# Values and first projections around the end of a windowed attention: projections of the next turn moved ahead of the output projection, value copies tied to the blocks of queries that read their places

## The chip, the cores and the metric

The program runs on one core of one Trainium2 chip. The metric is the device time of one execution in microseconds (us). Three executions of the kernel before took 1873.70, 1876.35 and 1876.93 us; the median is 1876.35.

## What is computed

Two residual layers over 4096 tokens of 256 channels. Layer 0 adds a diagonal state space branch and a windowed transformer of two inner layers; layer 1 adds a recurrence with decay and a product with pooling. The change lies in the windowed transformer alone. Its inner layer, for batch 2 of 2048 places:

```python
def _layer(x, wqkv, qs, ksc, wo, lg, lb, w1, b1, w2, b2):
    h = shift_token(x)                     # second half of the channels one place later
    q, k, v = jnp.split(h @ wqkv, 3, axis=-1)
    q, k, v = (to_heads(q), to_heads(k), to_heads(v))      # 8 heads of 64
    q = l2norm(q) * qs
    k = l2norm(k) * ksc
    q, k = rotary_xpos(q, k)
    o = local_attention(q, k, v)           # windows of 128; each sees itself and the one before
    x = x + o.reshape(b, n, INNER) @ wo
    h = shift_token(x)
    h = (h - h.mean(-1)) / jnp.sqrt(h.var(-1) + 1e-05) * lg + lb
    a, g = jnp.split(h @ w1 + b1, 2, axis=-1)
    return x + (a * jax.nn.gelu(g, approximate=False)) @ w2 + b2
```

## The kernel before

The windowed transformer is `stage_windows`. Channels lie on partitions, places along the free axis. A **turn** handles one chunk of 512 places in one inner layer: 8 chunks and 2 layers make 16 turns (`TURNS`). The turns are loops on each of the engines, and inside a turn each engine has its own order, written out by hand; engines meet only at semaphores. `now(engine, signal, turn, k)` waits until the k-th event of that turn has come, `earlier` waits for an event of the turn before.

A turn n has these stages. TensorE works through them in this order:

- **Attention of turn n** (`attend`). The 4 windows by 4 pairs of heads are 16 units; unit u is window u // 4. For each: scores (`scores`, two units at a time, banks 0 to 3 in turns), VectorE masks them and finds the top (`mask_and_top`), ScalarE takes the exponential and its sum (`softmax`), VectorE inverts the sum, GpSimd scales the probabilities (`norm_probs`), TensorE transposes them (`turn_probs`, banks 4 and 5 in turns), VectorE copies even units and ScalarE odd ones out of PSUM (`copy_turned`), and TensorE weighs the values with them (`weigh_values`, banks 6 and 7). Window w reads places w and w + 1 of the tile `V`. When a window's 4 units are through, ScalarE and VectorE write its output as two bf16 parts into `oT` (`copy_output`, `split_output`).
- **Values of turn n + 1** (`values(n + 1, w)`, w = 0 to 3): 6 products into bank 2 + w. A float32 operand is kept as two bf16 parts, and a product of two such operands is three matmuls (`product_of_parts`, L98 to L100). ScalarE copies bank 2 + w into place 1 + w of `V` (`values`, L1895). Place 0 is the last one of the turn before, copied by GpSimd once the attention is over (`carry`, signal `carried`); all four copies of ScalarE waited for it.
- **Projection out of turn n** (`project_out`): 24 products from `oT` into banks 7 and 6. VectorE adds the residual and forms the sum for the mean (`middle`).
- **Projections of turn n + 1** (`project(n + 1, j)`, j = 0 to 7: queries and keys): 6 products each, bank 2 + j % 4. The first four wait until their bank's values are in `V` (`v_ready`). ScalarE copies each out twice (`copies(j)`: scaled into `raw`, L1911, and squared into `raw2`, L1912), and SP exchanges the halves of `raw` by four DMAs for each group of two (`exchange_halves`).
- **Mean and variance** of turn n (L1503, L1507): between them VectorE centres (L1783, L1785), ScalarE squares (L1967), VectorE adds the squares (`sum_squares`, L1790). After the variance ScalarE takes logarithm and exponential (`norm_scale`, L1971 and L1973), VectorE scales (`scale_centred`, L1795), ScalarE rounds into the high part of `normed` (`split_normed`, L1978), VectorE writes the low part (L1801).
- **Sums of squares and spread norms** of turn n + 1 (`sum_squares`, L1408; `spread_norms`, L1419), each in two halves. The first half's sum writes bank 1, where the variance was, so it waits for the first `rs_ready` (the logarithm). ScalarE's `norms` (L1918, L1921) lies between a sum and its spread. VectorE turns queries and keys by position: `with_cosines`, `with_sines`, `rotate`, `scale_unit` for four groups.
- **Feed forward of turn n** (`feed_forward`), with the second half's sum and spread and the first scores of turn n + 1 among its products.

So two turns overlap in every engine, and the order of the projections among mean, variance and the sums decides what fills TensorE's time while another engine works. In a line of the trace `oT` as input of L98 to L100 is the projection out or, as `normed` is a part of it, the feed forward; `layer_parts,shifted` is `values`; `shifted,layer_parts` is `project`; `norm_work` holds the probabilities in the attention and the centred and squared channels after it.

## Time and profile before

| | |
|---|---|
| median of three runs | 1876.35 us |
| the profiled execution's own time | 1875.68 us |
| its span, first to last instruction | 1873.7 us |
| busy TensorE, VectorE, ScalarE, GpSimd | 1658.7, 1271.6, 1106.4, 587.6 us |
| transposition of probabilities L1453 | 1024 matmuls, 156.4 us |
| copy of values L1895, ScalarE | 64, mean 598 ns |
| copies of projections L1911 and L1912, ScalarE | some 680 and 590 ns |

A row of the timeline gives start, duration, engine, line and operation, what it writes and reads, how many were merged, and in brackets how long the engine had been idle and who released it. The duration of a matmul runs to its modelled end, so in a dense row the next one starts before it: 512 bf16 columns take 0.38 us each and start 0.22 us apart. Idle time on an engine that is not the bottleneck costs nothing.

### The profile page before, as it was taken

How to read it: one execution, taken by the hardware profiler on the slowest of the kernel's cores; microseconds unless marked ns; L12 is line 12 of the kernel's file. 1: busy time of each engine (PE TensorE's matmuls, PEld its weight loads, DVE VectorE, ACT ScalarE, POOL GpSimd, SP SyncE). 2: the span in 40 equal slices, each digit the busy share in tenths (PEclk: the TensorE clock that was granted, in tenths of full speed). 3: DMA queues.
4: the chain of work that ended last, by engine and by line, in shares of the span. 5: the costliest groups of instructions: out<-in, count | busy, mean ns of one | idle time of the engine just before them, and what ended most of it. 6: DMA issues, size and time to landing. Idle time of an engine off the chain costs nothing. (4 is left out here: it accounts for less than half of the span.)

```text
span 1873.7 us, 35034 instructions
## 1 busy us (share of the span) xinstructions
PE 1658.7 (89%) x11012; PEld 886.3 (47%) x11128; DVE 1271.6 (68%) x2814; ACT 1106.4 (59%) x2406; POOL 587.6 (31%) x791
## 2 busy tenths in 40 slices
PE   3669999958999999999999999999999999767996
PEld 3534444425445455454554545545445454334665
DVE  7744545355967769678686686866968768428986
ACT  4724343336766667666676676756766667417773
POOL 1437575603314134142341422413324133210000
PEclk9889999979999999999999999999999999879998
DMA  3741313141221302213132231121311201052110
GB/s 104 193 131 52 103 51 97 58 102 22 57 45 22 67 20 47 45 22 67 22 80 57 75 68 23 44 45 22 67 36 31 55 20 38 1 119 54 53 39 34
DMA packets 77302, 107.13 MB, mean 57 GB/s; under 512 B 10856, under 2 KB 52920, under 8 KB 76984
## 3 DMA queue, kind: packets, MB, share of 16 engines
q1 hardware_dynamic: 75064, 102.16, 21.5%
q0 software_dynamic: 2176, 4.19, 1.4%
q8 instruction: 32, 0.52, 0.1%
q14 instruction: 30, 0.25, 0.0%
HBM read 57.70 MB, written 14.90 MB: 39 GB/s over the span
## 5 line engine op out<-in xcount | busy, mean ns | idle before, releaser
L2049 POOL TENSOR_SCALAR norm_work<-norm_work,inv_sums 128x256 f32<-128x256 f32 x512 | 257.4, 515 | 230.6 <-DVE inv_sums L1740 229.8
L1943 ACT ACTIVATE norm_work<-masked,neg_top 128x256 f32<-128x256 f32 x512 | 255.0, 499 | 90.3 <-DVE neg_top L1732 81.7
L2057 POOL TENSOR_TENSOR wide<-hidden,wide 128x512 bf16<-128x512 f32 x80 | 108.4, 1355 | 569.3 <-ACT wide L1984 569.3
L1732 DVE CUSTOM_DVE_ANT_0 masked<-banks,mask 128x256 f32<-128x256 f32 x496 | 188.2, 419 | 19.8 <-PE banks L1435 12.1
L1453 PE MATMUL banks<-ident,norm_work 128*128 128x128 f32 x1024 | 156.4, 282 | 41.7 <-ACT wide L1950 21.9
L100 PE MATMUL banks<-oT,layer_parts 128*128 128x512 bf16 x448 | 170.4, 380 | 0.8
L99 PE MATMUL banks<-oT,layer_parts 128*128 128x512 bf16 x432 | 164.4, 381 | 4.8 <-issue 2.4
L98 PE MATMUL banks<-oT,layer_parts 128*128 128x512 bf16 x417 | 159.2, 382 | 4.8 <-DVE oT L1801 4.4
L1453 PEld LDWEIGHTS banks<-ident,norm_work 128*128 128x128 f32 x1024 | 110.3, 141 | 96.3 <-POOL norm_work L2049 46.4
L1469 PE MATMUL banks<-wide,V 128*64 128x128 f32 x2048 | 143.4, 280 | 0.0
L1469 PEld LDWEIGHTS banks<-wide,V 128*64 128x64 f32 x2048 | 108.9, 136 | 27.7 <-issue 25.0
L1435 PE MATMUL banks<-kT,q_hat 64*64 64x192 f32 x2048 | 113.8, 338 | 6.3 <-DVE kT L1682 6.3
L1076 POOL TENSOR_TENSOR hankel<-hg,hankel 128x512 bf16<-128x512 f32 x64 | 77.1, 1206 | 96.8 <-ACT hankel L1008 96.8
L1746 DVE COPY wide<-banks 128x512 f32<-128x512 f32 x128 | 87.4, 683 | 18.5 <-PE banks L1469 18.0
L100 PE MATMUL banks<-shifted,layer_parts 128*128 128x512 bf16 x255 | 97.0, 380 | 0.8
L98 PE MATMUL banks<-shifted,layer_parts 128*128 128x512 bf16 x256 | 97.3, 380 | 0.1
L1943 ACT ACTIVATION_READ_ACCUMULATOR norm_work<-masked,neg_top 128x1 f32 x512 | 96.2, 188 | 0.0
L1658 DVE TENSOR_TENSOR with_cos<-raw,rope 128x1024 f32<-128x1024 f32 x64 | 92.4, 1443 | 4.5 <-ACT raw L1911 4.5
L1895 ACT ACTIVATE V<-banks 128x512 f32<-128x512 f32 x64 | 35.0, 598 | 95.7 <-PE banks L100 95.2
L99 PE MATMUL banks<-shifted,layer_parts 128*128 128x512 bf16 x241 | 91.5, 379 | 0.0
L1751 DVE TENSOR_TENSOR oT<-banks,oT 128x512 bf16<-128x512 f32 x64 | 43.5, 680 | 70.6 <-ACT oT L1954 70.6
L1950 ACT ACTIVATE wide<-banks 128x512 f32<-128x512 f32 x128 | 74.2, 579 | 26.9 <-PE banks L1453 26.6
(334 smaller groups left out, 3634.0 us busy)
## 6 DMA issues: line engine op xcount, KB each, us to landing
halves_swapped<-raw SPq DMA_DIRECT2D x256, 128.0 KB, 2.3
rope<-in_rope SPq DMA_DIRECT2D x64, 256.0 KB, 4.6
late<-in_weights SPq DMA_DIRECT2D x16, 523.0 KB, 5.2
next_layer<-late SPq DMA_DIRECT2D x16, 261.5 KB, 3.8
tk_x<-in_x SPq DMA_DIRECT2D x8, 512.0 KB, 4.3
layer_parts<-lags SPq DMA_DIRECT2D x8, 512.0 KB, 7.8
gate_branch<-ACC SPq DMA_DIRECT2D x8, 512.0 KB, 3.1
x_rows<-in_x SPq DMA_DIRECT2D x8, 512.0 KB, 4.3
```

What stands on the lines that cost most here:

```text
L98: nc.tensor.matmul(out, w(HI), x(HI), start=start, stop=False)
L99: nc.tensor.matmul(out, w(LO), x(HI), start=False, stop=False)
L100: return nc.tensor.matmul(out, w(HI), x(LO), start=False, stop=stop)
L1435: last = mm(ps[queries, score_bank(d, e), i * 2 * WINDOW + keys.start:i * 2 * WINDOW + keys.stop], q_hat[rows, p, w * P + queries.start:w ...
L1453: last = turn_over(ps[:, 4 + u % 2, at:at + P], probs[:, u % (DEEP + 1), e, b * P:(b + 1) * P], m["ident"][:, :])
L1469: last = mm(ps[e * HEAD:(e + 1) * HEAD, 6 + w % 2, p * P:(p + 1) * P], V[:, w + b, h * HEAD:(h + 1) * HEAD], probsT[:, u % DEEP, e, b, :], ...
L1658: v.tensor_tensor(with_cos[:, slots(g), :], raw[:, slots(g), :], table(2 * (g % 2)), ALU.mult)\
L1732: v.tensor_tensor_reduce(masked(u, e), ps[:, bank, at:at + 2 * WINDOW], mask_first[:, :] if first and w == 0 else mask[:, :], 1.0, -MASKED ...
L1746: v.tensor_copy(probsT_flat[:, u % DEEP, :], ps[:, 4 + u % 2, :]).then_inc(pt_even.sem, 1)
L1943: f(probs[:, u % (DEEP + 1), e, :], masked(u, e), ACT.Exp, scale=-1.0, bias=neg_top[:, u % DEEP, e:e + 1], accum_out=sums[:, w, h:h + 1]). ...
L2049: g.tensor_scalar(probs[:, u % (DEEP + 1), e, :], probs[:, u % (DEEP + 1), e, :], inv_sums[:, w, 2 * p + e:2 * p + e + 1], 1.0, ALU.mult, ...
L2057: g.tensor_tensor(hh[:, LO, j, :], hidden[:, j % 2, :], hh[:, HI, j, :], ALU.subtract)\
```

## The change

On TensorE, `values(n + 1, 0)` is put ahead of the transposition of unit 13, and waits for the masks of 14 units only; `values(n + 1, 1)` is put ahead of the weighing of unit 13. Projections 0 and 1 of the next turn stand ahead of the projection out, projection 2 ahead of the mean, projections 3, 4 and 5 between mean and variance, and nothing between variance and the first sum of squares; projections 6 and 7 follow it, both ahead of the spread norms. On ScalarE a copy of values waits until the units that read its place are through, and only the last one for `carried`; two copies stand ahead of the last copy of the attention's output, one behind it, and the last one ahead of copy 2 of the projections. The square, the norm's scale and the high part's rounding shift by one among the copies. On VectorE the cosines of group 0 stand at the head of `middle`, and in the feed forward's preparation the sines of both groups and the cosines of group 1 are taken in another order, the wait for `carried` later.

```diff
@@ TensorE, attend
                     if d < UNITS // 2:
                         scores(n, d)
+                    if next_made is not None and d == UNITS // 2:
+                        now(pe, s_masked, n, 4 * (UNITS // 2 - 1))
+                        values(next_made, 0)
                     both(turn_probs, 2 * d - 3)
+                    if next_made is not None and d == UNITS // 2 + 1:
+                        values(next_made, 1)
                     both(weigh_values, 2 * d - 5)
-                    if next_made is not None and d >= UNITS // 2:
-                        now(pe, s_masked, n)
-                        values(next_made, d - UNITS // 2)
@@ TensorE, turn
                     values(n + 1, 2)
+                    project(n + 1, 0)
+                    project(n + 1, 1)
                 project_out(n, wo_in.at(layer, 0))
                 if more:
                     probs_turned(pe, n, UNITS - 1)
                     values(n + 1, 3)
-                if more:
-                    project(n + 1, 0)
-                    project(n + 1, 1)
+                    project(n + 1, 2)
                 mean(n)
                 if more:
-                    project(n + 1, 2)
                     project(n + 1, 3)
+                    project(n + 1, 4)
+                    project(n + 1, 5)
                 variance(n)
                 if more:
-                    project(n + 1, 4)
                     sum_squares(n + 1, 0, n)
-                    project(n + 1, 5)
                     project(n + 1, 6)
+                    project(n + 1, 7)
                     spread_norms(n + 1, 0)
-                    project(n + 1, 7)
@@ VectorE
             def queries_and_keys_and_feed_forward(n):
 
-                now(dve, carried, n + 1)
                 sum_squares(n)
-                with_cosines(n + 1, 0)
                 with_sines(n + 1, 0)
+                with_cosines(n + 1, 1)
                 scale_centred(n)
-                with_cosines(n + 1, 1)
-                split_normed(n)
                 with_sines(n + 1, 1)
                 rotate(n + 1, 0)
+                split_normed(n)
                 rotate(n + 1, 1)
+                now(dve, carried, n + 1)
                 scale_unit(n + 1, 0)
@@
-            def middle(n, chunk):
-
+            def middle(n, chunk, more):
+
+                if more:
+                    with_cosines(n + 1, 0)
@@ ScalarE
-            def values(n):
-                if not isinstance(n, int) or n > 0:
-                    now(act, carried, n)
-                for w in range(SUB):
-                    now(act, v_done, n, w + 1)
-                    f(V[:, 1 + w, :], ps[:, 2 + w, :], ACT.Copy).then_inc(v_ready.sem, 1)
+            def values(n, w, last_turn):
+                if last_turn is not None:
+                    now(act, o_done, last_turn, min(PAIRS * (w + 2), UNITS))
+                    if w == SUB - 1:
+                        now(act, carried, n)
+                now(act, v_done, n, w + 1)
+                f(V[:, 1 + w, :], ps[:, 2 + w, :], ACT.Copy).then_inc(v_ready.sem, 1)
@@ ScalarE, queries_and_keys
                 for j in range(2 * PAIRS):
+                    if last_turn is not None and j == 2:
+                        values(n, SUB - 1, last_turn)
                     copies(j)
-                    if last_turn is not None and j == 1:
+                    if last_turn is not None and j == 2:
                         square(last_turn)
-                    if last_turn is not None and j == 3:
+                    if last_turn is not None and j == 4:
                         norm_scale(last_turn)
-                    if last_turn is not None and j == 4:
                         split_normed(last_turn)
@@ ScalarE, attend
+                    if u == UNITS + 4 and next_made is not None:
+                        values(next_made, 0, n)
+                        values(next_made, 1, n)
                     if u >= 8 and (u - 8) % PAIRS == 0:
                         copy_output((u - 8) // PAIRS)
@@ ScalarE, turn
-                attend(n)
+                attend(n, n + 1 if loads is not None else None)
                 if loads is not None:
-                    values(n + 1)
+                    values(n + 1, 2, n)
```

**TensorE at the end of the attention.** L1469 are the weighings of units 9 and 10, L1453 the transpositions of units 13 and 14, `layer_parts,shifted` the values; L1258 is the helper `now`, a wait or the register arithmetic for one. Before:

```order
L1469 MATMUL banks<-wide,V 64x128 [waits wn_pt_even]
L1469 MATMUL banks<-wide,V 64x128 x3
L1258 REGISTER_ALU
L1453 MATMUL banks<-ident,norm_work 128x128 [waits wn_pt_odd,wn_p_normed]
L1453 MATMUL banks<-ident,norm_work 128x128 x3
L1258 REGISTER_ALU
L1258 REGISTER_ALU [waits wn_p_normed]
L1453 MATMUL banks<-ident,norm_work 128x128 [waits wn_pt_even]
L1453 MATMUL banks<-ident,norm_work 128x128 x3
L1469 MATMUL banks<-wide,V 64x128 [waits wn_pt_odd]
L1469 MATMUL banks<-wide,V 64x128 x3
```

and now:

```order
L1469 MATMUL banks<-wide,V 64x128 [waits wn_pt_even]
L1469 MATMUL banks<-wide,V 64x128 x3
L1258 REGISTER_ALU
L1258 ISA [waits wn_s_masked]
L98 MATMUL banks<-layer_parts,shifted 128x512 [waits wn_shift_ready]
L99 MATMUL banks<-layer_parts,shifted 128x512
L100 MATMUL banks<-layer_parts,shifted 128x512
L98 MATMUL banks<-layer_parts,shifted 128x512
L99 MATMUL banks<-layer_parts,shifted 128x512
L100 MATMUL banks<-layer_parts,shifted 128x512
L1453 MATMUL banks<-ident,norm_work 128x128 [waits wn_pt_odd,wn_p_normed]
L1453 MATMUL banks<-ident,norm_work 128x128 x3
```

The six products of values 0 have come between the weighing of unit 10 and the transposition of unit 13.

**TensorE behind the variance.** L1507 is the variance (L1509 now), L1408 the first sum of squares, `shifted,layer_parts` a projection. Before:

```order
L1507 MATMUL banks<-norm_work,mean_of 128x512 [waits wn_squares_summed]
L1258 ISA
L98 MATMUL banks<-shifted,layer_parts 128x512 [waits wn_raw2_ready,wn_raw_ready]
L99 MATMUL banks<-shifted,layer_parts 128x512
L100 MATMUL banks<-shifted,layer_parts 128x512
L98 MATMUL banks<-shifted,layer_parts 128x512
L99 MATMUL banks<-shifted,layer_parts 128x512
L100 MATMUL banks<-shifted,layer_parts 128x512
L1258 REGISTER_ALU
L1258 REGISTER_ALU [waits wn_raw2_ready]
L1408 MATMUL banks<-raw,pairs 32x512 [waits wn_rs_ready]
L1408 MATMUL banks<-raw,pairs 32x512 x3
```

and now:

```order
L1509 MATMUL banks<-norm_work,mean_of 128x512 [waits wn_squares_summed]
L1258 REGISTER_ALU
L1258 REGISTER_ALU [waits wn_raw2_ready]
L1408 MATMUL banks<-raw,pairs 32x512 [waits wn_rs_ready]
L1408 MATMUL banks<-raw,pairs 32x512 x3
L1258 REGISTER_ALU
L98 MATMUL banks<-shifted,layer_parts 128x512 [waits wn_raw2_ready,wn_raw_ready]
L99 MATMUL banks<-shifted,layer_parts 128x512
L100 MATMUL banks<-shifted,layer_parts 128x512
L98 MATMUL banks<-shifted,layer_parts 128x512
```

The projection that stood between the variance and the sum of squares is gone; what followed the sum follows still.

**ScalarE at the end of the attention.** L1950 (now L1954) is the copy of the transposed unit 15, L1954 (now L1958) the copy of the last window's output, the copies into `V` are those of the values, L1911 (now L1914) the first copy of projection 0. Before:

```order
L1950 ACTIVATE wide<-banks 128x512 [waits wn_o_done]
L1954 ACTIVATE oT<-banks 128x4x128 [waits wn_o_done]
L1258 ISA
L1258 ISA [waits wn_carried]
L1895 ACTIVATE V<-banks 128x512 [waits wn_v_done]
L1258 REGISTER_ALU
L1895 ACTIVATE V<-banks 128x512 [waits wn_v_done]
L1258 REGISTER_ALU
L1895 ACTIVATE V<-banks 128x512 [waits wn_v_done]
L1258 REGISTER_ALU
L1895 ACTIVATE V<-banks 128x512 [waits wn_v_done]
L1258 ISA [waits wn_wqkv_in,wn_ffn_in]
```

and now:

```order
L1954 ACTIVATE wide<-banks 128x512 [waits wn_o_done]
L1258 ISA [waits wn_o_done]
L1898 ACTIVATE V<-banks 128x512 [waits wn_v_done]
L1258 REGISTER_ALU [waits wn_o_done]
L1898 ACTIVATE V<-banks 128x512 [waits wn_v_done]
L1958 ACTIVATE oT<-banks 128x4x128 [waits wn_o_done]
L1258 REGISTER_ALU [waits wn_o_done]
L1898 ACTIVATE V<-banks 128x512 [waits wn_v_done]
L1258 ISA [waits wn_wqkv_in,wn_ffn_in]
L1255 ISA [waits wn_qk_done]
L1914 ACTIVATE raw<-banks,neg_q_col 128x512 [waits wn_ss_done]
```

Two copies of values stand ahead of the last output's copy, one behind it; the fourth follows after the copies of projection 1, and none of these three waits for `carried`.

## Rows read from the trace of the kernel before

**Rows 1.** The page: busy time and instructions; granted TensorE clock by slice

```profile
PE 1658.7 (89%) x11012; PEld 886.3 (47%) x11128; DVE 1271.6 (68%) x2814; ACT 1106.4 (59%) x2406; POOL 587.6 (31%) x791
...
PEclk9889999979999999999999999999999999879998
```

**Rows 2.** Timeline, TensorE, end of one attention to the mean: start, duration, instruction, idle

```profile
597.09 1.09 PE L1469 MATMUL banks<-wide,V 128*64 128x128 f32 x16
...
598.96 0.63 PE L1453 MATMUL banks<-ident,norm_work 128*128 128x128 f32 x4 [0.78 <-ACT wide L1950]
...
599.82 0.65 PE L1453 MATMUL banks<-ident,norm_work 128*128 128x128 f32 x4 [0.23 <-POOL norm_work L2049]
...
606.28 0.39 PE L98 MATMUL banks<-layer_parts,shifted 128*128 128x512 bf16 x1
...
607.77 0.39 PE L98 MATMUL banks<-oT,layer_parts 128*128 128x512 bf16 x1
...
616.86 1.02 PE L1503 MATMUL banks<-rs,mean_of 128*128 128x512 f32 x2
```

**Rows 3.** Timeline, TensorE, the same turn from the mean on

```profile
617.72 0.38 PE L98 MATMUL banks<-shifted,layer_parts 128*128 128x512 bf16 x1
...
619.02 0.38 PE L98 MATMUL banks<-shifted,layer_parts 128*128 128x512 bf16 x1
...
621.14 1.13 PE L1507 MATMUL banks<-norm_work,mean_of 128*128 128x512 f32 x2 [0.66 <-DVE norm_work L1790]
...
627.54 1.14 PE L1419 MATMUL banks<-rk,spread 32*128 32x512 f32 x8 [0.27 <-ACT rk L1921]
...
628.61 0.39 PE L98 MATMUL banks<-shifted,layer_parts 128*128 128x512 bf16 x1
...
631.35 1.07 PE L1408 MATMUL banks<-raw,pairs 128*32 128x512 f32 x8
```

**Rows 4.** Timeline, GpSimd, the scalings of unit 15

```profile
600.20 0.93 POOL L2049 TENSOR_SCALAR norm_work<-norm_work,inv_sums 128x256 f32<-128x256 f32 x2 [0.51 <-DVE inv_sums L1740]
```

**Rows 5.** Timeline, ScalarE, the same turn after the mean

```profile
619.24 1.06 ACT L1967 ACTIVATE norm_work<-norm_work 128x1024 f32<-128x1024 f32 x1 [1.01 <-DVE norm_work L1785]
...
622.30 0.69 ACT L1971 ACTIVATE rs<-banks,consts 128x512 f32<-128x512 f32 x1
...
624.83 1.33 ACT L1978 ACTIVATE oT<-norm_work,ff_cols 128x512 bf16<-128x512 f32 x2
...
626.05 0.69 ACT L1918 ACTIVATE rk<-banks,consts 128x512 f32<-128x512 f32 x1
...
627.39 0.67 ACT L1911 ACTIVATE raw<-banks,neg_q_col 128x512 f32<-128x512 f32 x1
...
628.44 0.69 ACT L1911 ACTIVATE raw<-banks,qk_cols 128x512 f32<-128x512 f32 x1
...
630.13 0.69 ACT L1911 ACTIVATE raw<-banks,qk_cols 128x512 f32<-128x512 f32 x1 [0.51 <-PE banks L100]
```

**Rows 6.** Timeline, VectorE, the same turn

```profile
614.00 0.69 DVE L1781 TENSOR_TENSOR rs<-mid 128x512 f32<-128x512 f32 x1
...
623.69 1.41 DVE L1795 SCALAR_TENSOR_TENSOR norm_work<-norm_work,ff_cols,rs 128x512 f32<-128x512 f32 x2 [0.34 <-ACT rs L1973]
...
625.03 1.22 DVE L1658 TENSOR_TENSOR with_cos<-raw,rope 128x1024 f32<-128x1024 f32 x1
...
626.16 1.41 DVE L1801 SCALAR_TENSOR_TENSOR oT<-norm_work,ff_cols,oT 128x512 bf16<-128x512 f32 x2
```

**Rows 7.** Tile halves_swapped, two turns; then the page's DMA issues

```profile
L1328 SPq DMA_DIRECT2D halves_swapped<-raw x28: 507/584/597, 545.0 to 634.5; - x28
...
DMA to landing us min/median/max: 2.2/2.3/2.4
...
rope<-in_rope SPq DMA_DIRECT2D x64, 256.0 KB, 4.6
```

**Rows 8.** Timeline, TensorE, the variance of the last turn

```profile
1617.58 2.08 PE L1507 MATMUL banks<-norm_work,mean_of 128*128 128x512 f32 x2 [3.32 <-DVE norm_work L1790]
```

7 lines of the change are left out of this document (4 added, 3 removed).

## The prediction

> **What bounds the kernel now.** I read the page first: TensorE is busy 89% of the span, VectorE 68%, ScalarE 59%, and through the slices of the windowed attention, the 10th to the 34th, its granted clock is at nine tenths or more [rows 1]. So TensorE is the bound, and a change is worth only what it does to TensorE's own idle time.
>
> I then read TensorE's timeline for one turn (one chunk of 512 places; there are 16, and they repeat to within some tenths of a microsecond). The stretch that the change touches runs from the last units of the attention to the second sum of squares. It has five waits. Before the mean: 0.78 us ahead of the transposition of unit 13, which waits for ScalarE's copy of unit 11 (L1950), and 0.23 us ahead of unit 14, which waits for GpSimd; and a projection out that starts at 607.77 although the values before it, begun at 606.28, take 1.30, so 0.19 late, for VectorE's last part of `oT` [rows 2]. After the mean: 0.66 ahead of the variance, for VectorE's squares, and 0.27 ahead of the spread norms, for ScalarE's exponential [rows 3].
>
> **The change part by part.** No arithmetic is added or removed: every matmul, copy and transfer is there before and after. Only places and waits move, so the sum is made of waits.
>
> *Values 0 ahead of the transposition of unit 13.* Six products, 1.30 us (one projection has the same six: 619.02 less 617.72 [rows 3]). They need banks 2 and 3 free of unit 13's scores, which is long masked by then. They fill both waits. The weighing of units 9 and 10 that starts at 597.09 ends, the values run to about 599.4, and unit 13 starts there, after ScalarE's copy; unit 14 follows at about 600.0, after GpSimd is through with it. Unit 15 would start at about 601.5, and GpSimd's two scalings of unit 15, begun at 600.20, are done at 601.13 [rows 4]: no new wait, with 0.3 to spare. Gain 0.78 + 0.23 = 1.01.
>
> *Projections 0 and 1 ahead of the projection out.* They give VectorE 2.6 us for the last part of `oT`: the 0.19 goes. They need `V` copied out of banks 2 and 3, and that is why ScalarE now copies each block of values when the units that read its place are through. Of itself this copying is worth nothing: the old projection 0 did not wait for it. In ScalarE's queue two copies stand ahead of the last copy of the attention's output; both find their values made before that output is, so they delay nothing. Values 3 and projection 2 (2.6 us) then cover VectorE's path to the mean's input: the projection out is 24 products, 5.2 us, so it ends at 612.97; that input, begun at 614.00, is ready at 614.69, 1.7 later [rows 2, 6]. The mean thus starts 0.78 + 0.23 + 0.19 = **1.20 us** earlier than its place in the work says. The idle column goes by modelled ends that overlap; by start times it may be 0.2 more, which I keep for the range.
>
> *Three projections between mean and variance, where there were two.* The mean takes 0.86 (616.86 to 617.72), three projections 3.90, the change of kind some 0.09: the variance starts 4.85 after the mean. Its input comes 4.28 after it, as it did (621.14 less 616.86) [rows 2, 3]. The wait of 0.66 goes.
>
> *No projection between variance and sum of squares.* This is the price. Counted from the variance's start, all by durations of [rows 2 to 6]:
> - The first sum of squares writes bank 1, which holds the variance until ScalarE's logarithm has read it. The variance would end at 1.02 (the mean's length, as it comes without a wait), the logarithm runs 1.05 to 1.74, the sum starts at 1.80. TensorE was free at 0.86: **a new wait of 0.94**, where projection 4 used to stand.
> - Sum of squares 1.0, projections 6 and 7 2.6, the change of kind 0.09: TensorE is at the spread norms at 5.49. Their input: VectorE's scaling starts 1.39 after the logarithm did (623.69 less 622.30), 2.44; its second result is there at 3.85 (1.41); ScalarE's second rounding starts at 3.90 and takes 0.61 (half of 626.05 less 624.83), so the norms' logarithm starts at 4.51; the spread norms start 1.49 after that (627.54 less 626.05): 6.00. **Wait 0.51**, in place of 0.27.
> - Spread norms end at 7.07. The feed forward needs VectorE's low parts. VectorE: scaling to 3.78 (1.34), sines of group 1 and one rotation at 1.13 each to 6.04, low parts 1.41 to 7.45. **Wait 0.43**.
> - The first gate product ends at 8.8. The second sum of squares needs ScalarE's last copy: copies 5, 6 and 7 start at 5.85 (1.34 after 4.51), 6.90 and 7.95 (1.05 apart), and the sum can start 1.22 after the last (631.35 less 630.13): 9.17. **Wait 0.27**.
>
> So the second sum of squares starts 4.85 + 9.17 = 14.02 after the mean. It started 14.49 after it, with one projection more in between; without it that is 13.19. This part **loses 0.83 us**.
>
> *VectorE's and SP's queues.* The cosines of group 0 now stand at the head of VectorE's middle, between the attention and the projection out, where VectorE was idle (1.1 us of work against a projection out of 5.2): nothing waits. The sines of group 1 are the exchange to watch. Copy 3 of ScalarE now follows the square, which starts 2.38 after the mean (619.24) and takes 1.06; its result is there some 4.0 after the mean [rows 5]. SP issues four transfers, 0.58 apart, and the last lands 2.3 after its issue [rows 7]: 8.3 after the mean. VectorE comes to those sines at 4.85 + 3.78 = 8.6. It fits, by 0.3, and another 0.3 is hidden since ScalarE and not VectorE bounds the second sum of squares.
>
> *After the second sum of squares* nothing is moved on TensorE, and VectorE has less left to do than before. All that follows shifts as one.
>
> *Sum.* 1.20 gained, 0.83 lost: 0.37 us a turn. The last turn has no next one, so 15 turns: 5.6 us. The profiled execution took 1875.68 (span 1873.7), 0.7 under the median of 1876.35; by its own time the sum gives 1870.1, by the median **1870.8**. Bounds of the unknown: the four new waits were never seen. At the least each ends as computed and the start times' 0.2 is real: 0.57 a turn, 1867.8. At the most the variance's reader is as late as it is now (1.16 instead of 1.05), and the restarts after a wait cost their 0.1: 0.15 a turn, 1874.1. I take the middle, as it adds rows that all stand in this stretch.
>
> A rule speaks against the change. First the trace: in the last turn, where TensorE waited 3.32 us for the variance's input, the variance took 2.08 us against 1.13 in an earlier one [rows 3, 8], which is the lower of the clock's two levels, 1.2 GHz in place of 2.4; with today's waits of up to 0.78 the granted clock stays full [rows 1]. The Trainium skill says in "TensorE: Matmul & The Clock Gate", Part 1 (the clock gate), that the full clock is kept up by activity and lost by idling. By that rule gathering four waits behind the variance is worse than five scattered ones. The longest new one is 0.94, near the 0.78 that costs nothing and far from 3.32, so I leave the clock as it is, and give the other case its chance below.
>
> **The rivals.**
> - *The wait only moves.* The end of the attention has a rhythm of four engines, and a wait that is filled at unit 13 can return at unit 15 or at the weighing of 13, since ScalarE and GpSimd come no earlier. For it: the margin at unit 15 is only 0.3. Against it: these engines were already through with their units. If half of the 1.20 returns, 0.60 less 0.83 is a loss of 0.23 a turn, 3.5 us: 1879.8; if a third returns, nothing changes: 1876.8. No measurable change in either.
> - *Slower: the exchange of group 1 comes late.* Place: VectorE's sines of group 1, in front of the low parts for which the feed forward waits. It decides from 0.6 us of delay on. The same queue's loads of `rope` take 4.6 to land [rows 7]; if the exchange were that late, 2.3 more, 1.7 would show in each turn, 1.3 net of the gain: +20 us, 1896. A part of it, 1 us, gives 1876 and counts as no change. Against it: the exchanges of today land in 2.2 to 2.4.
> - *Slower: the clock falls* behind the variance in each turn. The next matmuls at half clock, for as long as one sum of squares takes, cost 1.0 a turn: +9, 1886.
> - *A larger gain.* All waits at the attention's end are worth their start times, and the chain behind the variance is quicker, as VectorE and ScalarE have fewer things in their queues: 0.75 a turn, 1865.
>
> **How the numbers follow.** My forecast, with its own range of 1867 to 1873, has 54%; the larger gain 9%; the wait that only moves 26%, the exchange late by a part 2%, late in full 5%, the clock 4%. A measurement of this kernel can tell about 0.2%, 3.75 us, from no change, that is below 1872.6 or above 1880.1. Of the forecast's case 2 points lie above 1872.6: faster is 52 + 9 = 61%. Slower is 5 + 4, and 1 point of the wait that moves: 10%. No change is the rest, 29%. The range of 8 in 10 goes from 1865 to 1878: it leaves out the late exchange, the clock, and the tails.
>
> **What would show it.** TensorE's timeline of a turn: no wait at units 13 and 14; none before the variance; new ones of about 0.9 before the first sum of squares (released by the logarithm into `rs`), 0.5 before the spread norms, 0.4 before the first gate product, 0.3 before the second sum of squares; the time from one mean to the next down by some 0.4. I am wrong if waits stand at unit 15 or at the weighing after it, if the sum of the waits behind the variance is above 2.6 or below 1.8, or if the granted clock there is below 1.00.

## The result, and the profile after

The changed kernel takes **1857.45 us**, median of five executions (1856.65 to 1861.96); the kernel before took 1873.70 beside it (1871.15 to 1876.93). The ratio is 0.9921, 95% interval 0.9909 to 0.9934: faster by 0.8%. The forecast was 1870.8 with a range from 1865 to 1878: the sign was right, the size was not, and the time lies below the range. Only 2.65 of the 13.35 us between forecast and result are the base, 1876.35 then and 1873.70 now; by the ratio the change would have brought 1876.35 to 1861.5, below the range too.

The page's row of busy time:

```profile
PE 1656.4 (89%) x11128; PEld 888.9 (48%) x11128; DVE 1271.7 (69%) x2814; ACT 1111.6 (60%) x2406; POOL 587.6 (32%) x791
```

Its work and, slice by slice, its granted clock are those of [rows 1]; what went is idle time. (The 116 more matmuls of TensorE are records that the trace before lacks; its weight loads are 11128 in both.) TensorE's timeline from the weighings of units 9 and 10 to the mean, the place of [rows 2]:

```profile
591.03 1.09 PE L1469 MATMUL banks<-wide,V 128*64 128x128 f32 x16
...
593.36 1.05 PE L1453 MATMUL banks<-ident,norm_work 128*128 128x128 f32 x8
594.34 1.09 PE L1469 MATMUL banks<-wide,V 128*64 128x128 f32 x16
595.37 0.66 PE L1453 MATMUL banks<-ident,norm_work 128*128 128x128 f32 x4
...
597.25 1.53 PE L1469 MATMUL banks<-wide,V 128*64 128x128 f32 x24
...
610.40 1.02 PE L1505 MATMUL banks<-rs,mean_of 128*128 128x512 f32 x2
```

No row has a bracket: TensorE waits for nobody here. The two transpositions of four that had 0.78 and 0.23 of idle time ahead of them are one row of eight, and the weighings of 13, 14 and 15 are one row of 24. The same turn from the variance on, the place of [rows 3], and the next mean:

```profile
615.15 1.02 PE L1509 MATMUL banks<-norm_work,mean_of 128*128 128x512 f32 x2
...
616.95 1.06 PE L1408 MATMUL banks<-raw,pairs 128*32 128x512 f32 x8 [0.78 <-ACT rs L1978]
...
621.15 1.14 PE L1419 MATMUL banks<-rk,spread 32*128 32x512 f32 x8 [0.42 <-ACT rk L1924]
622.84 0.38 PE L98 MATMUL banks<-oT,layer_parts 128*128 128x512 bf16 x1 [0.56 <-ACT raw L1914]
...
624.34 1.07 PE L1408 MATMUL banks<-raw,pairs 128*32 128x512 f32 x8
...
686.72 1.02 PE L1505 MATMUL banks<-rs,mean_of 128*128 128x512 f32 x2
```

The wait before the variance is gone, and of the four foreseen behind it three show. The third is put down to a copy of ScalarE. But VectorE's low parts end at 622.61, 0.23 before the product, and 0.23 is also the distance in the run e3 below, where the same wait is put down to them:

```profile
621.20 1.41 DVE L1803 SCALAR_TENSOR_TENSOR oT<-norm_work,ff_cols,oT 128x512 bf16<-128x512 f32 x2
```

A turn, from mean to mean, takes 76.32 us where it took 77.28 (694.14 less 616.86): 0.96 less, 14.4 in 15 turns, and the ratio's 0.0079 of some 1872 is 14.8. It is not this turn alone: over 14 turns of the two inner layers the mean is 76.16 where it was 77.11, 0.95 less. The two profiled executions are further apart, 1856.65 against 1875.68: 5.3 us of that lie ahead of the windowed attention, whose first sum of squares starts at 389.49 against 394.75. The nine other profiles of this study, whose code up to there is the same, have it anywhere from 388.7 to 393.0, so I count that part as the execution's and not the change's. The two traces are 5.0 us apart already at a matmul from `U` and `E` in the state space branch (159.72 against 154.68), which the change does not touch.

TensorE's turn in stretches, by start times, in all the kernels of this study. A projection is 1.30; the kernels with one more of them ahead of the mean, and so one less behind it, are marked, and the text allows for it.

| kernel | weighing of 9 and 10 to mean | mean to variance | mean to second sum of squares | mean to mean | ratio to before |
|---|---|---|---|---|---|
| before | 19.77 | 4.28 | 14.49 | 77.28 | 1 |
| changed | 19.37, one more | 4.75 | 13.94, one less | 76.32 | 0.9921 |
| e1 values only | 18.26 | 4.28 | 14.49 | 75.78 | 0.9880 |
| e2 projections only | 20.87, one more | 4.76 | 13.95, one less | 77.84 | 1.0049 |
| e9 values 0 alone | 18.52 | 4.28 | 14.50 | 75.80 | 0.9906 |
| e10 values 1 alone | 19.52 | 4.28 | 14.49 | 77.04 | 0.9979 |
| e5 copies wait for `carried` | 20.26, one more | 4.75 | 13.94, one less | 77.23 | 0.9994 |
| e3 one behind the variance | 19.37, one more | 4.28 | 13.75, one less | 76.13 | 0.9923 |
| e7 and low parts first | 19.37, one more | 4.28 | 13.59, one less | 75.98 | 0.9895 |
| e6 spread out | 18.07 | 5.25 | 13.99 | **75.08** | **0.9821** |
| e8 cosines at the head | 22.76 | 7.11 | 15.82 | 81.59 | 1.0367 |

### The profile page after: what moved, and what is told of

Same layout as the page of the kernel before. It is cut to its first block and busy times, and to the rows that moved or that the text cites. A ratio compares the mean times of both kernels' runs of the same rounds, so it can differ in the third digit from the quotient of the medians.

```text
span 1854.9 us, 35153 instructions
## 1 busy us (share of the span) xinstructions
PE 1656.4 (89%) x11128; PEld 888.9 (48%) x11128; DVE 1271.7 (69%) x2814; ACT 1111.6 (60%) x2406; POOL 587.6 (32%) x791
## 5 line engine op out<-in xcount | busy, mean ns | idle before, releaser
L98 PE MATMUL banks<-oT,layer_parts 128*128 128x512 bf16 x448 | 170.7, 381 | 14.2 <-ACT raw L1914 7.2
L1453 PE MATMUL banks<-ident,norm_work 128*128 128x128 f32 x1024 | 154.2, 283 | 26.2 <-POOL norm_work L2057 16.7
L100 PE MATMUL banks<-oT,layer_parts 128*128 128x512 bf16 x448 | 170.3, 380 | 0.0
L99 PE MATMUL banks<-oT,layer_parts 128*128 128x512 bf16 x448 | 170.3, 380 | 0.0
L1453 PEld LDWEIGHTS banks<-ident,norm_work 128*128 128x128 f32 x1024 | 110.7, 141 | 76.8 <-POOL norm_work L2057 30.2
L1469 PE MATMUL banks<-wide,V 128*64 128x128 f32 x2048 | 140.5, 279 | 0.0
L1469 PEld LDWEIGHTS banks<-wide,V 128*64 128x64 f32 x2048 | 109.5, 137 | 25.4 <-issue 25.2
L100 PE MATMUL banks<-shifted,layer_parts 128*128 128x512 bf16 x256 | 97.3, 380 | 0.0
L99 PE MATMUL banks<-shifted,layer_parts 128*128 128x512 bf16 x256 | 97.1, 379 | 0.0
L98 PE MATMUL banks<-shifted,layer_parts 128*128 128x512 bf16 x256 | 97.1, 379 | 0.0
L98 PEld LDWEIGHTS banks<-oT,layer_parts 128*128 128x128 bf16 x448 | 43.8, 98 | 99.7 <-issue 24.5
L1671 DVE TENSOR_TENSOR with_cos<-with_cos,halves_swapped 128x1024 f32<-128x1024 f32 x64 | 90.3, 1411 | 0.1
```

The source lines that it names most:

```text
L98: nc.tensor.matmul(out, w(HI), x(HI), start=start, stop=False)
L99: nc.tensor.matmul(out, w(LO), x(HI), start=False, stop=False)
L100: return nc.tensor.matmul(out, w(HI), x(LO), start=False, stop=stop)
L1453: last = turn_over(ps[:, 4 + u % 2, at:at + P], probs[:, u % (DEEP + 1), e, b * P:(b + 1) * P], m["ident"][:, :])
L1469: last = mm(ps[e * HEAD:(e + 1) * HEAD, 6 + w % 2, p * P:(p + 1) * P], V[:, w + b, h * HEAD:(h + 1) * HEAD], probsT[:, u % DEEP, e, b, :], ...
L1671: v.tensor_tensor(with_cos[:, slots(g), :], with_cos[:, slots(g), :], halves_swapped[:, slots(g), :], ALU.add)\
```

## The experiments

**The change's two halves.** The change has a part in `attend` and a part behind it. e1 is the kernel before with the first alone (TensorE's values 0 and 1, nothing on any other engine):

```diff
+                    if next_made is not None and d == UNITS // 2:
+                        now(pe, s_masked, n, 4 * (UNITS // 2 - 1))
+                        values(next_made, 0)
                     both(turn_probs, 2 * d - 3)
+                    if next_made is not None and d == UNITS // 2 + 1:
+                        values(next_made, 1)
                     both(weigh_values, 2 * d - 5)
-                    if next_made is not None and d >= UNITS // 2:
-                        now(pe, s_masked, n)
-                        values(next_made, d - UNITS // 2)
```

> The kernel before with the places of values 0 and 1 on TensorE alone. Theory A (pauses by start times): units 9 to 15 with values 0 and 1 lose the 0.85 us ahead of the transposition of unit 13, 0.46 within the transpositions of 13 and 14, and some 0.2 in fewer switches of kind, 1.51 us a turn; nothing is paid behind the variance, so 15 x 1.51 = 23 us: 0.988 of the kernel before, and faster than the whole change (0.992). Theory B (the gain comes from elsewhere, such as ScalarE's earlier copies into V, with the attention's end worth the 1.01 of the idle column at most): 15 us at most, 0.992 or more.

e2 is the changed kernel with just this piece undone.

> The change without the new places of values 0 and 1 on TensorE: projections, copies and VectorE's order as changed. Theory A: gains the 0.2 before the projection out, pays 0.75 a turn between the mean and the second sum of squares: +0.55 x 15 = +8 us, 1.0044 of the kernel before, slower. Theory B: a part of the gain stays, 0.998 or less.

Measured: e1 1850.09 us, 0.9880 (0.9862 to 0.9898); e2 1881.54 us, 1.0049 (1.0035 to 1.0063). Theory A stands in both. The first half gains 1.50 us a turn and the second **loses** 0.56, and together they make 0.94, what the change has within 0.02. So the halves don't help each other, and the second, most of the diff, makes the kernel slower. Of e2, TensorE's two stretches:

```profile
599.62 0.63 PE L1453 MATMUL banks<-ident,norm_work 128*128 128x128 f32 x4 [0.79 <-ACT wide L1952]
...
618.62 1.02 PE L1503 MATMUL banks<-rs,mean_of 128*128 128x512 f32 x2
...
625.18 1.07 PE L1408 MATMUL banks<-raw,pairs 128*32 128x512 f32 x8 [0.78 <-ACT rs L1976]
...
629.38 1.14 PE L1419 MATMUL banks<-rk,spread 32*128 32x512 f32 x8 [0.42 <-ACT rk L1922]
631.07 0.38 PE L98 MATMUL banks<-oT,layer_parts 128*128 128x512 bf16 x1 [0.56 <-ACT raw L1912]
...
632.57 1.07 PE L1408 MATMUL banks<-raw,pairs 128*32 128x512 f32 x8
```

Ahead of the mean it has 20.87 less 1.30 = 19.57, 0.20 under before: that is the 0.19 by which the projection out no longer waits for `oT`, seen alone. Behind it are the changed kernel's three waits: 13.95, less a projection of before 13.19, loses 0.76.

**The values, one by one.** e1's 1.51 us in its first stretch is far from the 1.01 of the idle column. e9 takes the placement of values 0 alone, with values 1 behind the weighings of 13 and 14 as before:

```diff
+                    if next_made is not None and d == UNITS // 2:
+                        now(pe, s_masked, n, 4 * (UNITS // 2 - 1))
+                        values(next_made, 0)
                     both(turn_probs, 2 * d - 3)
                     both(weigh_values, 2 * d - 5)
+                    if next_made is not None and d == UNITS // 2 + 1:
+                        values(next_made, 1)
```

> The kernel before with one step alone: values 0 ahead of the transposition of unit 13 (waiting for the masks of 14 units), values 1 behind the weighings of 13 and 14 as before. It splits the 1.51 us a turn that the two placements together gained, of which the idle column of the kernel before shows 1.01. Theory A (a wait of TensorE is worth its delay by start times, 0.85 before unit 13 and 0.46 before unit 14, and of the rest 0.04 comes with unit 15's transposition): this step alone gains 1.3 us a turn, a turn of 75.9 to 76.05 us where the kernel before has 77.28, ratio 0.988 to 0.991. Theory B (a wait is worth what the idle column says, and 0.5 us came from values 1, by the three weighings that now follow each other): a gain of 1.0, a turn of 76.25 to 76.35, ratio about 0.992. Theory C (the wait moves to the weighing of unit 13, which then follows the transposition of unit 15 without six products of values in between): a new wait there, a gain of less than 0.9.

e10 takes that of values 1 alone, with values 0 behind the weighings of 11 and 12:

```diff
                     both(turn_probs, 2 * d - 3)
+                    if next_made is not None and d == UNITS // 2 + 1:
+                        values(next_made, 1)
                     both(weigh_values, 2 * d - 5)
-                    if next_made is not None and d >= UNITS // 2:
+                    if next_made is not None and d == UNITS // 2:
                         now(pe, s_masked, n)
-                        values(next_made, d - UNITS // 2)
+                        values(next_made, 0)
```

> The kernel before with the other step alone: values 1 between the transposition of unit 15 and the weighing of unit 13, values 0 behind the weighings of 11 and 12 as before. Both waits (0.78 and 0.23) stay. Theory A: 0.15 to 0.25 us a turn from one switch of kind less, as weighings 13, 14 and 15 follow each other: a turn of 77.0 to 77.15, ratio about 0.998, which this measurement can hardly tell from 1. Theory B: 0.5 us a turn, 76.8, ratio 0.996.

Measured: e9 1856.94 us, 0.9906 (0.9890 to 0.9922), first stretch 1.25 shorter; e10 1870.12 us, 0.9979 (0.9967 to 0.9992), 0.25 shorter. Together 1.50, e1's 1.51. (In this turn e9's period, 75.80, is 0.23 shorter still, since a wait early in the next attention is 0.47 where it is 0.72 elsewhere; the other turns of this inner layer take 76.05, within Theory A's 75.9 to 76.05. The ratio, 17.6 us in 15 turns, says 1.17.) TensorE in e9, where the transposition of unit 15 is followed at once by the weighings of 13 and 14:

```profile
595.08 1.09 PE L1469 MATMUL banks<-wide,V 128*64 128x128 f32 x16
596.10 0.39 PE L98 MATMUL banks<-layer_parts,shifted 128*128 128x512 bf16 x1
...
597.41 1.05 PE L1453 MATMUL banks<-ident,norm_work 128*128 128x128 f32 x8
598.39 1.09 PE L1469 MATMUL banks<-wide,V 128*64 128x128 f32 x16
599.42 0.66 PE L1453 MATMUL banks<-ident,norm_work 128*128 128x128 f32 x4
600.00 1.09 PE L1469 MATMUL banks<-wide,V 128*64 128x128 f32 x16
```

The kernel before, from the weighing of 11 and 12 on:

```profile
600.40 1.09 PE L1469 MATMUL banks<-wide,V 128*64 128x128 f32 x16
...
602.74 0.60 PE L1453 MATMUL banks<-ident,norm_work 128*128 128x128 f32 x4
603.27 1.09 PE L1469 MATMUL banks<-wide,V 128*64 128x128 f32 x16
604.29 0.39 PE L98 MATMUL banks<-layer_parts,shifted 128*128 128x512 bf16 x1
...
605.69 0.66 PE L1469 MATMUL banks<-wide,V 128*64 128x128 f32 x8
```

No wait has moved. Before, 3.31 us pass from the weighing of 9 and 10, at 597.09 [rows 2], to that of 11 and 12, at 600.40; in e9 it is 3.31 again (595.08 to 598.39), now with six products of values inside, 1.31 long (596.10 to 597.41). So what they fill is 1.31 and not 1.01. Then e9 takes 1.61 to the weighing of 13 (598.39 to 600.00), where before took 2.87 with the six products between: less 1.31 that is 1.56, and 0.05 is given back. Theory A's 1.3 stands, and B and C fall.

Of e10, the transposition of unit 15 and what follows it:

```profile
601.94 0.60 PE L1453 MATMUL banks<-ident,norm_work 128*128 128x128 f32 x4
602.38 0.38 PE L98 MATMUL banks<-layer_parts,shifted 128*128 128x512 bf16 x1
...
603.77 1.53 PE L1469 MATMUL banks<-wide,V 128*64 128x128 f32 x24
605.23 0.39 PE L98 MATMUL banks<-layer_parts,shifted 128*128 128x512 bf16 x1
```

The weighings of 13, 14 and 15 take 1.46 in one row where they took 1.02 (603.27 to 604.29) and 0.59 (605.69 to 606.28) in two, and the transposition takes 0.44 between products where it took 0.53 ahead of a weighing: 0.15 and 0.09 make the 0.25, at A's upper end.

**The copies of values.** e5 is the changed kernel with three of ScalarE's four copies behind the attention again, the first waiting for `carried`; the fourth stays ahead of copy 2:

```diff
                 if last_turn is not None:
                     now(act, o_done, last_turn, min(PAIRS * (w + 2), UNITS))
-                    if w == SUB - 1:
+                    if w == 0:
                         now(act, carried, n)
...
-                    if u == UNITS + 4 and next_made is not None:
-                        values(next_made, 0, n)
-                        values(next_made, 1, n)
...
-                    values(n + 1, 2, n)
+                    for w in range(SUB - 1):
+                        values(n + 1, w, n)
```

> The change with ScalarE's copies of values as they were: after the attention's last output, the first of them waiting for the carried place of V. Theory A: projection 0 on TensorE waits for the first copy, which can start only after GpSimd's copy, some 1.4 us after the last weighing: a new pause of 0.8 us ahead of projection 0, nothing else, 15 x 0.8 = 12 us back: 0.9985 of the kernel before. Rival (the copies are off the path, as ScalarE idles there): 0.992, as the change.

Measured: 1871.41 us, 0.9994 (0.9983 to 1.0006): nearly the whole gain is gone, 0.91 us a turn. The one new row on TensorE, and the copies on ScalarE:

```profile
603.53 0.39 PE L98 MATMUL banks<-shifted,layer_parts 128*128 128x512 bf16 x1 [0.71 <-ACT V L1898]
```

```profile
602.88 1.57 ACT L1898 ACTIVATE V<-banks 128x512 f32<-128x512 f32 x3 [0.82 <-PE banks L100]
```

Projection 0 writes the bank that the copy frees. The first stretch is 0.89 longer than in the changed kernel (20.26 less 19.37), which is nearly the whole loss. Theory A's new wait stands (0.8 expected, 0.71 in the idle column), and its rival, copies that are off the path, falls: the early projections need the early copies, as the prediction said.

**One projection back behind the variance.** The new wait of 0.78 stands where projection 4 had been. e3 puts the sixth projection there, and ScalarE's copy of values 3 behind copy 1:

```diff
                     project(n + 1, 4)
-                    project(n + 1, 5)
                 variance(n)
                 if more:
+                    project(n + 1, 5)
                     sum_squares(n + 1, 0, n)
```

> The change with projection 5 moved from ahead of the variance to behind it. Theory A: a chain of ScalarE and VectorE runs from the variance to the second sum of squares in 9.19 us whatever TensorE does in between, and the variance can start 4.28 after the mean: 13.47 in place of 13.94 between mean and second sum, 0.47 less a turn, 7 us less than the change: 0.988 of the kernel before. A pause of 0.8 comes back ahead of the variance, the one of 0.78 ahead of the sum of squares goes, the one ahead of the spread norms shrinks from 0.42 to about 0.15. Rival: a projection only fills what another leaves, the pauses add up to the same, 0.992; or its later copy holds up ScalarE, above 0.993.

Measured: 1857.64 us, 0.9923 (0.9908 to 0.9939), a turn of 76.13: theory A missed, by 0.28 us a turn, and the ratio is the rival's 0.992. Theory A had seen the wait before the variance come back (it did: 0.66 in the idle column, and by start times 4.28 less 0.86 and 2.60, 0.82) and the waits behind it go; a larger one took their place. On TensorE and on VectorE:

```profile
619.79 1.14 PE L1419 MATMUL banks<-rk,spread 32*128 32x512 f32 x8
621.77 0.38 PE L98 MATMUL banks<-oT,layer_parts 128*128 128x512 bf16 x1 [0.84 <-DVE oT L1803]
```

```profile
617.85 1.22 DVE L1665 TENSOR_TENSOR halves_swapped<-halves_swapped,rope 128x1024 f32<-128x1024 f32 x1 [0.19 <-DMA halves_swapped<-raw]
618.99 1.22 DVE L1671 TENSOR_TENSOR with_cos<-with_cos,halves_swapped 128x1024 f32<-128x1024 f32 x1
620.13 1.41 DVE L1803 SCALAR_TENSOR_TENSOR oT<-norm_work,ff_cols,oT 128x512 bf16<-128x512 f32 x2
```

The gate's first product needs the low parts, and on VectorE they stand behind the sines of group 1, which wait for their exchange, and a rotation, which nobody is in a hurry for. e7 is e3 with that order changed:

```diff
                 scale_centred(n)
+                split_normed(n)
                 with_sines(n + 1, 1)
                 rotate(n + 1, 0)
-                split_normed(n)
                 rotate(n + 1, 1)
```

> The changed kernel with the sixth projection behind the variance, as in the run 'one behind the variance', and VectorE's low parts of the queries' channels placed ahead of the sines and the rotation of group 1. Theory A (of the second kind: with one projection behind the variance, VectorE's branch to the gate's first product sets the end there, because the low parts stand behind the sines and one rotation, which wait for the exchanged halves): the 0.84 us of waiting before the gate's first product goes, the low parts are done about 1.2 us earlier, and from the mean to the second sum of squares it takes 13.4 to 13.5 us where it took 13.75 in that run and 13.94 in the changed kernel. A turn of about 75.85 us, ratio to the kernel before about 0.988 (0.986 to 0.990). Theory B (ScalarE's row of copies, the squares and the root sets that end, as the forecast's accounting had it): the low parts' place changes nothing, the wait is put down to another engine, a turn stays at 76.1 and the ratio at 0.992.

Measured: 1852.27 us, 0.9895 (0.9878 to 0.9912). The 0.84 is gone, and the low parts start 2.34 earlier in the turn (8.38 behind the mean for 10.72). But only 0.16 us of it arrives at the second sum of squares (13.59 for 13.75), less than A's 0.25 to 0.35; that sum waits now, and for ScalarE's last copy:

```profile
624.38 1.06 PE L1408 MATMUL banks<-raw,pairs 128*32 128x512 f32 x8 [0.65 <-ACT raw L1915]
```

Each theory holds one branch: VectorE's low parts bound e3, and ScalarE's row of copies bounds e7, 0.16 shorter. The ratio fell by more, 0.0028, which is 0.35 a turn; the intervals of the two runs overlap, and the turn is the finer count.

**Spread out.** e6, edited against the changed kernel, gives each place where TensorE has nothing else what that place needs: one projection ahead of the projection out, one ahead of the mean, three between mean and variance, one behind the variance, two behind the sum of squares. ScalarE's and VectorE's rows follow, and VectorE's first cosines, which need copies 0 and 1, move out of `middle`:

```diff
@@ TensorE, turn
                     project(n + 1, 0)
-                    project(n + 1, 1)
                 project_out(n, wo_in.at(layer, 0))
...
-                    project(n + 1, 2)
+                    project(n + 1, 1)
                 mean(n)
                 if more:
+                    project(n + 1, 2)
                     project(n + 1, 3)
                     project(n + 1, 4)
-                    project(n + 1, 5)
                 variance(n)
                 if more:
+                    project(n + 1, 5)
                     sum_squares(n + 1, 0, n)
@@ VectorE
+                with_cosines(n + 1, 0)
                 sum_squares(n)
                 with_sines(n + 1, 0)
                 with_cosines(n + 1, 1)
                 scale_centred(n)
+                split_normed(n)
                 with_sines(n + 1, 1)
                 rotate(n + 1, 0)
-                split_normed(n)
@@ VectorE, middle
-                if more:
-                    with_cosines(n + 1, 0)
@@ ScalarE, queries_and_keys
-                    if last_turn is not None and j == 2:
-                        values(n, SUB - 1, last_turn)
                     copies(j)
+                    if last_turn is not None and j == 0:
+                        values(n, SUB - 1, last_turn)
...
+                    if last_turn is not None and j == 5:
                         split_normed(last_turn)
-                    if j == 4:
+                    if j == 5:
                         norms(0)
```

> Every theory together: one projection of the eight ahead of the projection to the model's width, one between the transposition of the last block and the mean, three between the mean and the variance, one behind the variance, two behind the sum of squares; VectorE's first cosines, which need the copies of projections 0 and 1, moved from the head of the middle to behind it; ScalarE's and VectorE's rows follow the same order, with the copy of values behind the first projection's copy. Theory A (what counts is that TensorE has a projection at hand at each of the five places where it has nothing else, and each place needs only about one projection of 1.30 us, the stretch between the mean and the variance three): a turn of 75.0 to 75.2 us, that is 2.1 to 2.3 us less than before and 1.2 less than the changed kernel, ratio 0.981 to 0.984, with a wait of about 0.55 left before the variance and 0.3 to 0.4 before the spread of the norms. Theory B (projections in the middle disturb what they stand between: VectorE's and ScalarE's steps of the normalization get behind copies and cosines, and the variance comes late): a turn of 76.3 us or more, ratio 0.992 or above, with a wait of over 1.5 us before the variance put down to VectorE or ScalarE.

Measured: **1838.80 us, 0.9821 (0.9805 to 0.9837)**, faster than the changed kernel by 1.0% and than e1, the next, by 0.6%. Its TensorE row:

```profile
607.68 1.02 PE L1505 MATMUL banks<-rs,mean_of 128*128 128x512 f32 x2
...
612.93 1.12 PE L1509 MATMUL banks<-norm_work,mean_of 128*128 128x512 f32 x2 [0.34 <-DVE norm_work L1791]
...
615.29 1.06 PE L1408 MATMUL banks<-raw,pairs 128*32 128x512 f32 x8
...
619.20 1.14 PE L1419 MATMUL banks<-rk,spread 32*128 32x512 f32 x8
...
621.67 1.07 PE L1408 MATMUL banks<-raw,pairs 128*32 128x512 f32 x8
```

One wait of 0.34 is left in the idle column between mean and second sum of squares; by start times it is 0.50 (5.25 against the changed kernel's 4.75, both with three projections), where A had 0.55. A had the turn (75.08, in 75.0 to 75.2) and the ratio; its wait of 0.3 to 0.4 before the spread norms does not show in the column. Theory B falls by its numbers, though a small part of what it describes is there: the input of the variance comes 0.97 later behind the mean than before (5.25 for 4.28).

The table says where the 1.24 comes from. Ahead of the mean e6 has exactly the changed kernel's stretch less one projection (19.37 less 1.30 is 18.07). Behind it e6 has six projections where the changed kernel has five, and takes 13.99 for 13.94. So the projection that moved costs 1.30 less in one place and 0.05 more in the other. It moved together with the low parts, the cosines and ScalarE's row; of these the low parts were measured by e7 and the cosines by e8, the places of ScalarE's copy, rounding and norms were not taken alone.

e8 is e6 with the cosines left at the head of `middle`.

> The run 'spread out' with one thing undone: VectorE's cosines of group 0 stand at the head of the middle again, as in the kernel before and in the changed one. They need the copy of projection 1, which now comes behind the projection to the model's width, and the sum that gives the stream, and so the mean, stands behind them on VectorE. Theory A (the place of these cosines is why two projections had to stand ahead of the projection to the model's width): TensorE waits 3 to 5 us before the mean or the operations beside it, a turn of 78.5 to 80.5 us, ratio 1.010 to 1.028, slower than the kernel before. Theory B (VectorE is far enough ahead there for the cosines to cost nothing): as 'spread out', within 0.3 us a turn.

Measured: 1942.23 us, 1.0367 (1.0350 to 1.0384), more than either theory said. On TensorE and VectorE:

```profile
625.32 1.56 PE L1505 MATMUL banks<-rs,mean_of 128*128 128x512 f32 x2 [4.52 <-DVE rs L1783]
626.67 0.64 PE L98 MATMUL banks<-shifted,layer_parts 128*128 128x512 bf16 x1
...
629.23 0.41 PE L98 MATMUL banks<-shifted,layer_parts 128*128 128x512 bf16 x1
```

```profile
621.65 1.22 DVE L1659 TENSOR_TENSOR with_cos<-raw,rope 128x1024 f32<-128x1024 f32 x1 [9.97 <-ACT raw L1914]
```

VectorE stands idle for 9.97 us ahead of one multiplication that wants copy 1, with the sum of the stream queued behind it. Theory B falls. So where the cosines stand is what ties two projections to the front of the projection out. The wait of 4.52 is in A's 3 to 5. What A left out is the clock. The busy time of TensorE, and its granted clock (the column PEclk), behind that wait:

```profile
core 0: us, PE busy (x) PEld busy (x) DVE busy (x) ACT busy (x) POOL busy (x), PEclk, DMA share, GB/s
...
625.00:628.00 3.00, 2.68 (x6) 0.92 (x7) 1.34 (x3) 0.00 (x0) 0.00 (x0) 0.64 0.11 25
628.00:632.00 4.00, 4.00 (x16) 1.50 (x14) 0.52 (x2) 2.54 (x4) 0.00 (x0) 0.84 0.00 0
632.00:636.00 4.00, 3.60 (x18) 1.16 (x18) 3.66 (x5) 3.97 (x9) 0.00 (x0) 1.00 0.58 130
```

The six products after the mean are 0.43 apart where a dense row has 0.22, and the mean takes 1.35 for 0.86: these products and part of the mean run at the lower of the clock's two levels, 1.2 GHz. Together it is 3.91 us (625.32 to 629.23) where 0.86 and 1.30 were enough, 1.75 more in this turn. In most other turns more of the mean runs at the lower level, and from mean to variance it takes 7.64 in place of 7.11.

## Why the prediction was right or wrong

In short: what is lost behind the variance was sized well, and what is gained ahead of the mean was sized too small, in two terms of the sum.

- **Three between mean and variance: right.** No wait is left; 4.75 instead of 4.85, as the change of kind, taken at 0.09, does not show.
- **The price behind the variance: right, within 0.19 at each step.** From the variance: first sum of squares 1.80 (forecast 1.80), spread norms 6.00 (6.00), first gate product 7.69 (7.50), second sum of squares 9.19 (9.17). The loss is 0.75 where 0.83 was foreseen: 0.10 less by the point before, 0.02 more here. Of the idle column the first wait is 0.78, not 0.94, as it is counted from the variance's modelled end; the fourth, 0.27, shows no bracket at all, since the gate's product ahead of it came 0.19 late and took most of it. So the column's waits add up to 1.76 (0.78, 0.42, 0.56), just under the 1.8 that the prediction named as a sign of being wrong. It had worked out its four waits, 2.15 together, by start times and did not say by which count the sign goes; the start times themselves came out.
- **Projections 0 and 1 ahead of the projection out: right,** and seen alone in e2: 0.20 for 0.19. That the copies' new waits are needed for it is e5's 0.91.
- **Values 0: the failed step, a term of the sum that was too small.** The prediction took "Gain 0.78 + 0.23 = 1.01" and kept the start times for the range ("by start times it may be 0.2 more"). They were the right count: e9 shows 1.25, 0.24 more. The prediction had used them for the waits after the mean, and the idle column for these two alone. Its answer stood in [rows 2]: 597.09 to 598.96 is 1.87 for a weighing that takes 1.02 where something follows at once, so 0.85 is lost and not 0.78; and from unit 13's transposition to the next weighing it takes 1.44 where eight transpositions in one row take 0.98 (593.36 to 594.34 above), so 0.46 is lost and not 0.23. That makes 1.31, and 0.05 is given back at unit 15.
- **Values 1: the other failed step, a term put at nothing.** The section on the change names the new place of values 1, and the prediction gave it neither a term nor a reason for none. e10 shows 0.25, from rows that are no longer broken up.
- **The sum.** 0.37 foreseen; 0.24 + 0.25 + 0.01 more gained ahead of the mean and 0.08 less lost behind it make 0.95; measured 0.96. Of the rivals "a larger gain" had the direction and half of the reason: the start times, yes, but the chain behind the variance was not quicker (9.19 for 9.17), and its 0.75 a turn was short of 0.96 as well.
- **The wait that only moves: it did not,** though its 26% made it the forecast's main doubt. e9 has the weighing of 13 right behind the transposition of 15 and still no wait. Of the margin of 0.3 at unit 15, on which it hung: in the changed kernel GpSimd is through with unit 15 at 595.07, and TensorE comes at 595.37, so the margin was true, and enough:

```profile
594.14 0.93 POOL L2057 TENSOR_SCALAR norm_work<-norm_work,inv_sums 128x256 f32<-128x256 f32 x2 [0.51 <-DVE inv_sums L1740]
```

- **The exchange of group 1: it fits, but by 0.1 and not by 0.3.** e3 shows when it lands, as its sines wait for it: they start 8.44 behind the mean (617.85 less 609.41). The changed kernel, with its copy 3 at the same distance from the mean, has them at 8.52 (618.92 less 610.40).
- **The clock: unhurt,** 1.00 from mean to second sum of squares, with waits of 0.78, 0.42 and 0.56 within 6 us (the row's last columns: granted clock, DMA share, GB/s):

```profile
610.00:625.00 15.00, 13.21 (x67) 4.79 (x65) 11.65 (x14) 11.54 (x19) 0.00 (x0) 1.00 0.28 62
```

  e8 shows the other end: a wait of 4.52 ahead of the mean, and a granted clock of 0.64 in the 3 us behind it. The Trainium skill says in "TensorE: Matmul & The Clock Gate", Part 1, that activity keeps the full clock up and idling loses it; e8's 0.64 agrees. What the prediction worked out from it, that four waits gathered behind the variance are worse than five scattered ones, did not show here: the granted clock stays at 1.00.

## What to carry to other kernels

Where one engine is the bound, give each of its empty places one piece of movable work of about its size; the change has its eight projections as 2, 1, 3, 0 and 2 in five places, and as 1, 1, 3, 1 and 2, with VectorE's and ScalarE's orders moved to fit, they gained 1.24 us a turn more. Price a wait of TensorE by start times: start to start with it, less start to start of the same row where something follows at once. Undo halves of a large change before keeping it all: here five lines gained 1.50 a turn and the rest lost 0.56, until the three engines' orders were fitted to it.

## What was not expected of the hardware

- The idle column understates what a pause of TensorE costs: 0.78 shown for 0.85, 0.23 for 0.46, the latter with the seams of the next point in it. The Trainium skill says in "Perfetto Trace Analysis", on the tensor engine's instruction, that the end of a matmul is estimated by the profiler and not observed; the trace agrees, as a row of 16 weighings is given 1.09 and the next matmul starts 1.02 after it. Over the whole kernel the idle time ahead of transpositions (the number behind the second bar) fell from 41.7 to 26.2 us, 1.03 in each of 15 turns, while 1.31 were filled there. The group before and after:

```profile
L1453 PE MATMUL banks<-ident,norm_work 128*128 128x128 f32 x1024 | 156.4, 282 | 41.7 <-ACT wide L1950 21.9
L1453 PE MATMUL banks<-ident,norm_work 128*128 128x128 f32 x1024 | 154.2, 283 | 26.2 <-POOL norm_work L2057 16.7 <-ACT wide L1954 9.3
```

- What stands on either side of four transpositions changes how long they take, start to start, without any wait: 0.44 us between products (e10), 0.49 from weighings to products (changed), 0.53 from products to weighings (before), 0.58 between weighings (e9), and eight in one row take 0.98. The four of unit 14, behind the wait of 0.23, take 0.58 too (599.82 to 600.40), no more than e9's without one. Where short pieces alternate, as weighings and values do, such seams cost: 24 weighings take 1.46 in one row and 1.61 in two.
- In the turn of e8 that is shown the lower clock after the wait of 4.52 cost 1.75 us, on top of the 4.69 by which the stretch to the mean was longer than in e6: more than a quarter of the loss of 6.51 (81.59 less 75.08).
